# Graph attention on one core: signs split anew between ScalarE and VectorE, GpSimd's order turned round, and sums put between the last projections

### Which function is being tuned?

```python
h = jnp.maximum(_layernorm(x, axis=-1), 0.0)          # x: 4096 x 128, f32
Wh = h @ W                                            # W: 128 x 128
s1 = Wh @ a1
s2 = Wh @ a2
e = jax.nn.leaky_relu(s1[:, None] + s2[None, :], negative_slope=0.2)
att = jnp.where(adj > 0, e, NEG_INF)                  # adj: 4096 x 4096, int32
att = jax.nn.softmax(att, axis=1)
return x + jax.nn.elu(att @ Wh)
```

### What does the change do?

On ACT, groups 2 and 3 of the prologue make two signs each instead of four; DVE makes 12 of the first 16 signs instead of 8, and its coding of edges and its quarter masks move to later groups. GpSimd makes a group's reciprocal deviation and offset ahead of the low part of Y instead of behind it, and DVE takes the statistics of rows 3 and 4 earlier. PE no longer runs keep-busy matmuls behind the projections from group 3 on; behind the projection of group 6 it sums the first quarter of the first half (16 matmuls), which the first half then leaves out. ACT's order of signs and sums in the first group of outputs moves a little, too.

```diff
             for g in range(G - 1):
+                if g + AHEAD < G:
+                    invert_std(g + AHEAD)
+                    shift_rows(g + AHEAD)
                 pool.wait_ge(high_ready, g + 1)
                 for b in range(B):
                     pool.tensor_tensor(Y[:, g * B + b, :, C:2 * C], ...
-                if g + AHEAD < G:
-                    invert_std(g + AHEAD)
-                    shift_rows(g + AHEAD)
...
             read_s12(0)
+            row_moments(3)
+            row_stats(3)
...
             for g in range(G):
                 scale_rows(g)
+                if g == 0:
+                    row_moments(AHEAD)
+                    row_stats(AHEAD)
                 if g == 1:
                     code_edges(0, 0)
-                    code_edges(0, 1)
                 if g == 2:
                     dve.wait_ge(row_done, 2)
                     dve.tensor_copy(s1row[:, GC:2 * GC], p_row[1]).then_inc(row_stored[1], 1)
-                    code_edges(0, 2)
+                    negate_s2(1)
+                    first_signs(1, 1)
                 if g == 3:
+                    code_edges(0, 1)
                     negate_s2(2)
-                    negate_s2(3)
                     first_signs(2, 2)
                 if g == 4:
-                    first_signs(3, 2)
-                    dve.wait_ge(dve_signs, DVE_SIGNS)
+                    negate_s2(3)
+                    first_signs(3, 3)
+                    dve.wait_ge(dve_signs, 3 * B)
                     masks(0, 0)
                 if g == 5:
                     masks(0, 1)
+                    code_edges(0, 2)
+                if g == 6:
+                    negate_s2(5)
+                    first_signs(5, 4)
                     code_edges(0, 3)
-                    negate_s2(5)
-                if g == 6:
-                    first_signs(5, 3)
+                if g == 7:
                     quarter_masks(2)
-                if g == 7:
                     quarter_masks(3)
                 if g + 1 < G:
                     read_s12(g + 1)
-                if g == 0:
-                    row_moments(3)
-                    row_stats(3)
...
-                if g + AHEAD < G:
+                if 0 < g < G - AHEAD:
                     row_moments(g + AHEAD)
                     row_stats(g + AHEAD)
...
                 if g in (2, 3):
-                    signs(0, 4 * g - 8, 4 * g - 5)
-                    signs(0, 4 * g - 5, 4 * g - 4, (1, 1 + DVE_SIGNS)[g - 2])
+                    signs(0, 2 * g - 4, 2 * g - 3)
+                    signs(0, 2 * g - 3, 2 * g - 2, (1, 1 + 3 * B)[g - 2])
...
-            signs(1, 0, 4)
+            signs(1, 0, 7)
             act.wait_ge(e_ready, 1)
             scale_sums(0, 0, True)
-            signs(1, 4, 6)
+            signs(1, 7, 9)
             scale_sums(0, 1, True)
-            signs(1, 6, 16)
+            signs(1, 9, 18)
             scale_sums(0, RT, True)
...
-            keep_busy(PJ[:, 0, :], 2)
+            keep_busy(PJ[:, 0, :], 4)
...
                 project(w)
                 if w <= ROWS:
                     spread_s1(w - 1)
-                else:
-                    if w == ROWS + 1:
-                        pe.wait_ge(shift_ready, 1)
-                    keep_busy(PR, 4)
+                if w == G - 2:
+                    wait_for_half(0, 0)
+                    for s in range(HS // 2):
+                        sum_a(0, 0, s)
+                        sum_b(0, 0, s)
...
-                    for j in range(HS // 2 if first and r in (2, 3) else 0, HS):
+                    for j in range(HS // 2 if first and r in (0, 2, 3) else 0, HS):
```

More of the change, by code:

```diff
@@ L56, in build @@
     ROWS = 2
-    DVE_SIGNS = 8
-    ACT_SIGNS = HS - DVE_SIGNS
     x_v = x.rearrange("(w p b) d -> p w (b d)", p=P, b=B)
@@ L464, in first_signs @@
                 for s in range(g * B, (g + 1) * B):
-                    dve.tensor_scalar(T8[:, (w + 1) % 2, s, :], s1row[:, w * GC:(w + 1) * GC], minus_s2[g][:, s - g * B:s - g * B + 1], float(EDGE), ALU.is_lt,
-                                      ALU.mult).then_inc(dve_signs, 1)
+                    dve.tensor_scalar(T8[:, (w + 1) % 2, s, :], s1row[:, w * GC:(w + 1) * GC],
+                                      minus_s2[g][:, s - g * B:s - g * B + 1], float(EDGE), ALU.is_lt, ALU.mult).then_inc(dve_signs, 1)
             def masks(w, r):
@@ L483, in quarter_masks @@
                 dve.wait_ge(signs_ready, HS + B)
-                dve.wait_ge(dve_signs, DVE_SIGNS + B)
+                dve.wait_ge(dve_signs, 4 * B)
                 dve.tensor_tensor(quarter(BT, r, 0), quarter(V, r, 0), quarter_signs(r, 0),
@@ L579, in _ @@
             dve.tensor_reduce(mm[:, 1:2], s12[:, :, 1], AX.X, ALU.min, negate=True).then_inc(mm_step, 1)
-            first_signs(7, 4)
+            first_signs(7, 5)
             dve.wait_ge(high_ready, G)
@@ L584, in _ @@
                               ALU.subtract).then_inc(y_ready, B)
-            dve.wait_ge(dve_signs, 2 * DVE_SIGNS)
+            dve.wait_ge(dve_signs, 5 * B)
             masks_behind_quarter(2)
@@ L738, in _ @@
             dve.wait_ge(row_done, ROWS)
-            first_signs(G - 1, 4, 1)
+            first_signs(G - 1, 5, 1)
             code_edges(0, 7)
@@ L745, in _ @@
             dve.wait_ge(mean_ready, 1)
-            dve.wait_ge(dve_signs, 2 * DVE_SIGNS + B)
+            dve.wait_ge(dve_signs, 6 * B)
             dve.wait_ge(flag_ready, 1)
@@ L903, in _ @@
                     signs(0, 2 * g + 12, 2 * g + 13)
-                    signs(0, 2 * g + 13, 2 * g + 14, (1, 1 + DVE_SIGNS)[g - 6])
+                    signs(0, 2 * g + 13, 2 * g + 14, (1, 1 + 2 * B)[g - 6])
             act.wait_ge(e_step, 2)
@@ L946, in _ @@
             act.wait_ge(row_stored[1], 1)
-            signs(1, 0, 4)
+            signs(1, 0, 7)
             act.wait_ge(e_ready, 1)
             scale_sums(0, 0, True)
-            signs(1, 4, 6)
+            signs(1, 7, 9)
             scale_sums(0, 1, True)
-            signs(1, 6, 16)
+            signs(1, 9, 18)
             scale_sums(0, RT, True)
-            signs(1, 16, S - B - 1)
+            signs(1, 18, S - B - 1)
             signs(1, S - B - 1, S - B, 1 + B)
@@ L1076, in wait_for_half @@
                 pe.sem_inc(half_started, 1)
+            turn_h(0)
+            pe.wait_ge(hT_ready, 1)
+            pe.wait_ge(warep_ready, 1)
+            nc.tensor.matmul(p_s2, warep[:, 1, :], columns(0, SHIFT_COLS), start=True, stop=True).then_inc(s2_spread, 1)
+            project(0)
+            for w in range(1, G):
+                turn_h(w)
+                project(w)
+                if w <= ROWS:
+                    spread_s1(w - 1)
+                if w == G - 2:
[3 more added lines that the diff above has]
+                        sum_b(0, 0, s)
             def group(w, first, last):
@@ L1115, in group @@
                         wait_for_half(w + (r + 1) // GH, (r + 1) % GH)
-            wait_for_half(0, 0)
             group(0, True, False)
```

### What did one profiled run look like?

One profiled execution on the slowest core, in us unless ns is written; L12 is line 12 of the kernel. 1 busy time (PEld: TensorE's weight loads), 2 busy tenths in 40 slices (PEclk: granted clock), 3 DMA queues, 4 the chain that ended last, 5 costly groups with the idle time before them and its releaser, 6 DMA issues.

```text
span 284.7 us, 6464 instructions
## 1 busy us (share of the span) xinstructions
PE 261.8 (92%) x2216; PEld 225.7 (79%) x2216; DVE 246.1 (86%) x496; ACT 195.4 (69%) x355; POOL 46.8 (16%) x78
## 2 busy tenths in 40 slices
PE   6755778999799999999999999999999999999991
PEld 5635667878588888888888888888888888888881
DVE  4796698999799998998799879987999799879983
ACT  2787997778999877787778777877787778001010
POOL 4389977220000010001000100010001000100000
PEclk9998759999999999999999999999999999999998
DMA  7999606119998999688868886988688878300000
GB/s 232 410 437 431 274 0 216 81 36 397 396 364 305 345 338 364 242 334 315 315 242 343 313 302 251 341 313 306 249 332 313 315 249 338 157 3 0 39 18 24
DMA packets 7524, 73.16 MB, mean 257 GB/s; under 512 B 902, under 2 KB 1556, under 8 KB 3028
## 3 DMA queue, kind: packets, MB, share of 16 engines
q1 hardware_dynamic: 6624, 69.47, 64.6%
q0 software_dynamic: 736, 3.42, 3.1%
q10 hardware_dynamic: 148, 0.07, 0.1%
HBM read 70.85 MB, written 2.11 MB: 256 GB/s over the span
## 4 chain that ended last, share of the span: by engine, by line
PE 76%; DVE 7%; ACT 7%; issue 4%; POOL 3%; DMA 1%; DVEq 1%; ACTq 0%
PE PB L1044 19%; PE PA L1040 19%; PE PR L1044 18%; PE TP L1040 18%; ACT T_mem L851 2%; ACT scratch L873 2%; POOL Y L376 2%; POOL rstd L356 1%; DVE V L429 1%; PE PT L1025 1%; DMA x_sb<-in_x 1%; ACT Y L865 1%; ACT T_mem L846 1%; DVE WhM L452 1%; ACT WhM L860 1%
## 5 line engine op out<-in xcount | busy, mean ns | idle before, releaser
L851 ACT ACTIVATE T_mem<-s1row,s (+1 forms) x236 | 147.8, 710 | 0.8 <-issue 0.3
L1040 PE MATMUL PA<-Y,V 128*128 128x258 f16 x512 | 115.3, 272 | 2.2 <-DVE WhM L612 2.2
L1044 PE MATMUL PB<-Y,BT 128*128 128x258 f16 x512 | 115.4, 273 | 0.0
L1040 PE MATMUL TP<-Y,V 128*128 128x258 f16 x512 | 113.7, 272 | 0.0
L1044 PE MATMUL PR<-Y,BT 128*128 128x258 f16 x512 | 113.6, 273 | 0.0
L429 DVE TENSOR_SCALAR V<-adj_sb 128x2048 uint8<-128x2048 int32 x64 | 79.1, 1238 | 14.5 <-PE PR L1044 9.9
L1040 PEld LDWEIGHTS PA<-Y,V 128*128 128x128 fp8e4 x512 | 50.1, 98 | 9.7 <-issue 2.4
L1040 PEld LDWEIGHTS TP<-Y,V 128*128 128x128 fp8e4 x512 | 50.1, 98 | 7.3
L1044 PEld LDWEIGHTS PB<-Y,BT 128*128 128x128 fp8e4 x512 | 49.5, 97 | 7.5
L1044 PEld LDWEIGHTS PR<-Y,BT 128*128 128x128 fp8e4 x512 | 49.5, 97 | 7.5
L437 DVE TENSOR_TENSOR BT<-V,T_mem 128x512 int32<-128x512 int32 x62 | 42.7, 689 | 1.7 <-ACT T_mem L851 1.5
(11 more groups left out here) (110 smaller groups left out, 182.8 us busy)
## 6 DMA issues: line engine op xcount, KB each, us to landing
adj_sb<-in_adjT SPq DMA_DIRECT2D x30, 2048.0 KB, 7.7
adj_sb<-in_adjT SPq DMA_DIRECT2D x4, 1024.0 KB, 10.3
x_sb<-in_x SPq DMA_DIRECT2D x8, 256.0 KB, 4.8
out<-scratch POOLq DMA_DIRECT2D x7, 256.0 KB, 3.2
s1row<-s_rows POOLq DMA_DIRECT2D x1, 1536.0 KB, 10.9
out<-scratch SPq DMA_DIRECT2D x4, 64.0 KB, 1.9
BT<-in_W ACTq DMA_DIRECT2D x1, 64.0 KB, 2.9
BT<-in_a ACTq DMA_DIRECT2D x2, 0.5 KB
```

The source lines that it names most:

```text
L851: act.activation(T8[:, (w + 1) % 2, s, :], s1row[:, bass.ds(w * GC, GC)], ACT.Sign, bias=s12[:, s, 1:2]).then_inc(signs_ready, count)
L1040: return nc.tensor.matmul(PA[b % 2][:, 0:2 * C], fp8_slot(V, r, s % HS), Y[:, s, 0, :], start=s == 0, stop=s == S - 1)
L1044: return nc.tensor.matmul(PB[b % 2][:, 0:2 * C], fp8_slot(BT, r, s % HS), Y[:, s, 1, :], start=s == 0, stop=s == S - 1)
```

### What were the times without the change?

| | |
|---|---|
| timed runs | 288.68 us (287.34 to 291.76) |
| profiled execution, its own time | 286.35 us |
| its span | 284.7 us |
| mean granted clock of TensorE | 0.972 |
| PE busy | 261.8 us (92%) |
| DVE busy | 246.1 us (86%) |
| ACT busy | 195.4 us (69%) |
| POOL busy | 46.8 us (16%) |
| first matmul of the sums | 46.18 us |

### Faster or slower?

The kernel now needs 0.54% more time.

The changed kernel takes 289.12 us, the median of 41 runs (286.81 to 291.44), and the kernel before 288.39 us, the median of as many (286.04 to 292.4). The ratio is 1.0054, with a 95% interval of 1.0031 to 1.0077: about 1.5 us slower, where 3.4 us faster had been forecast. The ratio leaves out every execution over 1.5% above the fastest of its own kernel (11 of the 41 before, 2 of the 41 after), and over all of them the medians are only 0.7 us apart, the changed kernel still the slower one. The profiled execution took 288.82 us, with a span of 287.1 us and a mean granted clock of 0.948.

The account below looks back on a forecast made before the run. DVE was taken to pace the kernel, waiting for ACT early and masking from 46 to 78 us. Its 7.0 us idle, less 1.7 and 2.3, gave 3.0: 288.7 to 285.7, with early statistics 285.3 us, range 281.5 to 288.5.

Parts of the forecast that it names:

- The offset of group 4 and ACT's signs: Prologue: offset first removes a 2.19 us wait, fewer signs in groups 2 and 3 save 2.6 us; ACT 4.7 us earlier.
- the forecast gain of 3.0 us: DVE before the first sums: 7.0 us idle, less 1.7 for signs and 2.3 of remaining waits for factors.
- No engine is full: Before the first sums at 46 us: DVE idles 7.0 us in thirty (20 to 50 us), waiting for ACT's factors.
- The early quarter of sums moves only TensorE: 16 matmuls put ahead, about 1.8 us; TensorE has 2.2 us in hand at group 1's start, so counted as nothing.
- The strongest way to slower: Without keep-busy matmuls, 1.2 GHz lasts into the first two halves: 3.2 us remain, slow sums delay transposes some 2 us; 291 us.
- the likeliest case: Whole kernel: 285.3 us; a result within 2% of the kernel before was given a chance of 0.81.
- DVE takes four signs over for 1.7 us: Prologue: the signs moved from ACT cost DVE 1.7 us of its 7.0 us idle time, leaving 5.3 us.

### Why was the prediction wrong: the quarter of sums was not free at half the clock?

**The main cause.** The change was slower because of TensorE's part, the two halves of it together. TensorE lost the keep-busy matmuls (work done only to keep it busy) behind the projections, and it got a quarter of the first sums (16 matmuls) in front of the last transposes. In the trace it ran at 1.2 GHz when that quarter came, and the transposes had to wait for it. With TensorE's part taken back alone the kernel took 286.2 us, a ratio of 0.9948 to the kernel before, where the whole change has 1.0054; that part alone on the kernel before made it slower, at 1.0067. With only the quarter put back it was 0.9979, with only the keep-busy matmuls back 0.9965.

**How it cost.** The 16 matmuls wait 0.98 us for Y and run 3.4 us at 1.2 GHz, where they take 1.8 us at full clock. The transposes of group 7 start behind them at 41.74 us; ScalarE (ACT) waits 1.76 us for them and VectorE (DVE) 1.54 us for the factors of group 6, where it waits 0.56 us with TensorE's part taken back (and 1.21 us in the kernel before). DVE had no slack to give: it paces the masks up to group 1. That is 1.0 us at DVE's scaling of group 7, near the end of the prologue, and 1.2 us at the start of group 1, against the kernel with TensorE's part taken back. The rest is the clock once more. From 80 to 84 us TensorE did 24 matmuls at a granted clock of 0.61 where the kernels with either half taken back did 38 at 1.00, and 14 matmuls at the 0.11 us of full clock (16 took 1.78 us) are 1.6 us. Together 2.8 us, of the 2.9 us between the traces of the kernel after and of the one with TensorE's part taken back, and the 3.1 us between their ratios. All eight traces agree on this second part: from DVE's last reading of sums ahead of group 1 to the end of the span it is 208.8 to 209.1 us in the three with the half clock behind the start of group 1, and 207.1 to 207.5 us in the five without.

The prediction's steps:

- **The offset of group 4 and ACT's signs: right.** The wait of 2.19 us is gone, two signs take 1.32 us instead of four in 2.55 us, and the scaling of group 3 came 2.9 us earlier. A lead as large as the forecast gain of 3.0 us was there at 26 us.
- **"No engine is full" ahead of the first sums: a wrong reading.** It held for DVE alone. In the kernel before GpSimd was busy 9.53 and 9.46 of each 10 us from 20 to 40 us, and ACT 9.65 us from 30 to 40 us. After the change DVE was busy 9.93 us from 20 to 30 us.
- **The early quarter of sums moves only TensorE, which has 2.2 us in hand, and is counted as nothing: this is the step that failed.** Together with the removal of the keep-busy matmuls it cost about 3 us; alone it cost nothing that could be measured. The step priced the 16 matmuls at full clock (1.8 us) and asked only whether TensorE's own end moved. What stands behind them in TensorE's list are the transposes that feed ACT and, through it, DVE, the engine that sets the pace. And the clock was at half there, as it had been for part of that time in the kernel before (0.66 over 30 to 40 us). The second loss, the half clock behind the start of group 1, is in no term of the sum.
- **The strongest way to slower** named the half clock and the transposes behind slow sums, "some 2 us", with a time of 291 us. Its second half, the transposes behind slow sums, is what happened, at 1.0 us. Its first half, the half clock lasting into the first two halves of sums, did not: these began at 44.34 us at full clock. The time came near its 291 us in part by another path, the half clock behind the start of group 1. It had no weight in the likeliest case, and its 291 us lay outside the stated range, which ended at 288.5 us.
- **DVE takes four signs over for 1.7 us: the work was right, its price in the new place was not.** The durations came from a place where GpSimd was not at Y (the low part of the prepared columns). After the change four signs beside that work take 3.39, 2.49 and 2.08 us. The Trainium skill, SBUF — State Buffer, section "SBUF: two separate sides", says that VectorE in a two-port mode and GpSimd share a pair of ports as an exclusive lock, so that one waits for the other's whole instruction. The traces agree in direction, with 3.39 us beside GpSimd's work on Y and 1.67 us beside an idle GpSimd; they do not show which mode the signs ran in. With GpSimd's subtraction replaced by a fill with zeros (the low part of Y left out) four signs took 2.34 us, the scaling of group 7 came 2.6 us earlier, and the kernel took 286.54 us against 289.12 us; the fill also makes GpSimd's own list shorter, so this is not the price of the collision alone. With TensorE's part taken back, the lead of 3.0 us at group 3 had shrunk to 1.2 us at group 7, and that fits this cost and the new places of DVE's other work, which no run takes apart.
- **The masks.** One pair of quarter masks (two operations of 0.42 us) moved from before the scaling of group 7 to behind it. That the lead looks larger at group 7 than at group 1 (1.2 against 0.3 us with TensorE's part taken back) is mostly this, and the prediction left it out.

What the parts are worth alone: GpSimd's offset ahead of Y, with the signs as they were, brought the scaling of group 7 forward by 1.0 us, and no change in time that could be measured (0.9995, 0.9945 to 1.0044). All but TensorE's part brings about 1.5 us by the ratio (0.9948) and 2.4 us by the medians of all runs (286.2 against 288.59 us), less than the 3.4 us forecast. The two traces show only 0.3 us of it, but the traced execution of the kernel before, at 286.35 us, was one of its fastest.

What stays open is the clock. From 30 to 40 us it was 0.55 to 0.83 in the four traced kernels with the keep-busy matmuls and 0.50 in the four without. But from 38 to 42 us, where the early quarter falls, it was 0.50 in the kernel before and in the one with TensorE's part taken back as well, and 1.00 with only the keep-busy matmuls put back; so it is not shown that these matmuls give that quarter full clock in every execution. Nor is it shown why the clock fell behind the start of group 1. TensorE's wait there is 2.1 to 2.2 us in all eight traced kernels; the clock fell behind it in the three traced kernels that have the early quarter without the keep-busy matmuls, and in none of the five others. The Trainium skill, TensorE: Matmul & The Clock Gate, section "What's actually happening", says that the monitor's window runs free of the kernel's start. By that, the same gap can lower the clock or not, by where it falls; the traces agree that the gap's length does not decide it, and with one trace for each kernel they do not show how often it happens. The mean granted clock of the other executions hints that the kernel before loses time to it too, at times: of 35 of its executions the nine with the lowest clock (0.961) took 288.6 to 290.6 us, while the ten under 287 us had 0.964 to 0.978. All twelve executions with TensorE's part taken back had 0.970 or more and took at most 287.9 us. The clock is not all of it: the slowest executions of the kernel before, at 291.8 to 292.1 us, had 0.965.

### What carries over to other kernels?

Work put into a gap of one engine is free only if it is done before the next thing in its list is wanted, at the clock that the engine will have there. Look up what stands behind it and who waits for that. When one change both removes filler from TensorE and relies on its speed, test the two halves apart: here taking back either one took the loss away. And when work is moved to another engine, take its price from a place where the same neighbour is busy: four signs of VectorE cost 1.7 us beside an idle GpSimd and up to 3.4 us beside a busy one.

### What did the runs show of the hardware that was not expected?

- Two waits of nearly one length had different sequels. In the kernel after, a wait of 2.75 us near 50 us was followed by some 3 us at half clock; with the keep-busy matmuls back a wait of 2.72 us at the same place was followed by none. Their timelines, of the kernel after and of that one:

```profile
52.62 0.40 PE L1041 MATMUL PA<-Y,V 128*128 128x258 f16 x1 [2.75 <-DVE V L485]
```

```profile
53.00 0.28 PE L1041 MATMUL PA<-Y,V 128*128 128x258 f16 x1 [2.72 <-DVE V L485]
```

- A fill with zeros on GpSimd, which reads nothing, still lengthened four signs of VectorE from 1.67 to 2.34 us.
- The half clock near 53 us cost nothing that could be seen at the end: TensorE had the time in hand, since it waited 2.2 us again at the start of group 1. The one behind that start was paid in full, since from there TensorE never waits long.
